# Four graph layers on one core: which nodes make a block, and how their rows are moved

### What is the reference?

```python
edge_index = stack([src, dst])                       # 50000 nodes x 128, 50000 edges
h = maximum(layernorm(x), 0); x = x + L0(h)          # two graph convolutions, weights W1, W2
h = maximum(layernorm(x), 0); x = x + L1(h)          # [h, mean of neighbours] @ W.T + b
h = maximum(layernorm(x), 0); x = x + L2(h)          # two sage convolutions, 128 -> 256 -> 128
h = maximum(layernorm(x), 0); x = x + L3(h)          # messages gelu([h[src], h[dst], weight] @ We1 + be1) @ We2,
                                                     # summed by dst, an update by two products, a layer norm
# every layer: segment_sum(something[src], dst, 50000)
```

### What was edited?

A block is now every fourth node of 512 consecutive ones: node n has place (n >> 2) & 127 in block 4 (n >> 9) + (n & 3). Four such blocks are a superblock, and only the 98 superblocks are ranked, so a group is 512 consecutive nodes of the table, x and out. A group's partition p holds nodes 4p to 4p + 3 in one row of 2 KB (4 KB in the pair table), and every group is loaded or stored by one transfer. The copy of x by rank is gone: its rows are loaded from x itself. The numbers of destination nodes for the gathers of pass 5 are made from block and place by six operations on VectorE, and the cutting of the node numbers has more integer steps than before.

```diff
+W4 = Q4 * P
+FULL = NODES // W4
+REST = (NODES - FULL * W4) // Q4
...
-        x_rank = dram("x_by_rank", [GROUPS, P, W4])
...
         def rows(t, g):
-            return t.rearrange("(g j p) d -> g p j d", j=Q4, p=P)[g]
+            return t[0:(t.shape[0] // W4) * W4, :].rearrange("(g p j) d -> g p (j d)", j=Q4, p=P)[g]
+        def node_rows(t, r):
+            return t[ds(r, W4), :].rearrange("(p j) d -> p (j d)", j=Q4)
...
-            staggered(sp, [(1, store0), (1, by_rank)])
+            staggered(sp, [(1, store0)])
...
             def placed(d, table, buf, ready, done):
...
-                    for j, r in enumerate(spots(g)):
-                        sp.dma_start(table[ds(r, P), :], q(buf[:, b, :])[:, j, :]).then_inc(done[b], 16)
+                    sp.dma_start(node_rows(table, spot(g, FULL)), buf[:, b, :]).then_inc(done[b], 16)
...
             def load2(i, b):
...
-                sp.dma_start(XB[:, b, 0:2 * P], x_rank[g][:, 0:2 * P]).then_inc(in_[b], 16)
...
-                sp.dma_start(XB[:, b, 2 * P:4 * P], x_rank[g][:, 2 * P:4 * P]).then_inc(in_[b], 16)
+                sp.dma_start(XB[:, b, :], node_rows(a["x"], spot(g, FULL - 1))).then_inc(in_[b], 16)
...
             def placed5(i, b):
...
-                for j, r in enumerate(spots(g)):
-                    sp.dma_start(pairs.rearrange("(n k) d -> n k d", k=2)[ds(r, P), :, :], T12[:, b, :, j * P:(j + 1) * P]).then_inc(st[b], 16)
+                sp.dma_start(node_rows(pairs.rearrange("(n k) d -> n (k d)", k=2), spot(g, FULL)), both(b)).then_inc(st[b], 16)
...
             def store6(i, b):
...
-                    sp.dma_start(out[ds(r, P), :], q(T2[:, b, :])[:, j, :]).then_inc(st[b], 16)
+                sp.dma_start(node_rows(out, spot(g, FULL - 1)), T2[:, b, :]).then_inc(st[b], 16)
...
-            for n in range(Q4):
-                for k in range(Q4):
-                    last = mm(ps[2][0:BC, 8 + 2 * n:10 + 2 * n], prec[:, k, n * BC:(n + 1) * BC], pair_in[:, k, :], start=(k == 0), stop=(k == Q4 - 1))
-            last.then_inc(s_ro, 1)
+            mm(ps[2][0:BC, 8:10], prec[:, :], pair_in[:, :], start=True, stop=True).then_inc(s_ro, 1)
...
             for t, lo, hi in ((src_o, slo, shi), (dst_o, dlo, dhi)):
-                link(v.tensor_scalar(cut_i[:], t[:], P - 1, None, ALU.bitwise_and))
-                link(v.tensor_copy(lo[:], cut_i[:]))
-                link(v.tensor_scalar(cut_i[:], t[:], 7, None, ALU.logical_shift_right))
-                link(v.tensor_copy(hi[:, 0:TILES], cut_i[:]))
+                v.tensor_scalar(cut_j[:], t[:], Q4 - 1, None, ALU.bitwise_and)
+                link(v.tensor_scalar(cut_i[:], t[:], 9, 2, ALU.logical_shift_right, ALU.logical_shift_left))
+                link(v.tensor_tensor(cut_i[:], cut_i[:], cut_j[:], ALU.bitwise_or))
+                v.tensor_copy(hi[:, 0:TILES], cut_i[:])
+                link(v.tensor_scalar(cut_j[:], t[:], 2, P - 1, ALU.logical_shift_right, ALU.bitwise_and))
+                link(v.tensor_copy(lo[:], cut_j[:]))
...
             for k in range(Q4):
-                link(v.tensor_scalar(tri[:, :], iota_f[0:BC, 0:BLOCKS], blk[:, k:k + 1], None, ALU.is_gt))
-                link(v.scalar_tensor_tensor(tri[:, :], crow, cntk[:, k:k + 1], tri[:, :], ALU.is_equal, ALU.mult))
-                link(v.scalar_tensor_tensor(prec[:, k, :], crow, cntk[:, k:k + 1], tri[:, :], ALU.is_gt, ALU.add))
+            link(v.tensor_scalar(tri[:, :], iota_f[0:BC, 0:BC], part_f[0:BC, :], None, ALU.is_gt))
+            link(v.scalar_tensor_tensor(tri[:, :], crow, cntk[:, :], tri[:, :], ALU.is_equal, ALU.mult))
+            v.scalar_tensor_tensor(prec[:, :], crow, cntk[:, :], tri[:, :], ALU.is_gt, ALU.add).then_inc(s_pr, 1)
...
+            node, part = (XB[:, k, 0:TILES].bitcast(I32) for k in range(2))
+            v.tensor_scalar(node, dstT[:, :], P - 1, 2, ALU.bitwise_and, ALU.logical_shift_left)
```

More of the change, by code:

```diff
@@ L34 @@
 PAD_NODE = NP - 1
-FULL = NODES // P
-REST = NODES - FULL * P
 STEPS = TILES + BLOCKS
@@ L52 @@
 W4 = Q4 * P
+FULL = NODES // W4
+REST = (NODES - FULL * W4) // Q4
 EPS = 1e-5
 LEADE = 7
-assert STEPS % US == 0 and WINS == GROUPS and TILES == GC * GROUPS and FULL % Q4 == 2
+assert STEPS % US == 0 and WINS == GROUPS and TILES == GC * GROUPS and FULL == GROUPS - 1 and NODES % Q4 == 0
 class Chain:
@@ L166, in program @@
         tab_a = sb("tab_a", [1, WINS, 4], I32)
-        tab_w = sb("tab_w", [1, GROUPS + 6], I32); tab_s = sb("tab_s", [1, BLOCKS], I32); tab_t0 = sb("tab_t0", [1, WINS + 2], I32)
+        tab_w = sb("tab_w", [1, GROUPS + 6], I32); tab_s = sb("tab_s", [1, GROUPS], I32); tab_t0 = sb("tab_t0", [1, WINS + 2], I32)
         six = [sb(f"six{k}", [P, 8 * GC], I32) for k in range(2)]
@@ L191, in program @@
         part_i = tmp("part_i", [P, 1], I32); part_f = tmp("part_f", [P, 1])
-        cut_i = tmp("cut_i", [P, TILES], I32)
+        cut_i = tmp("cut_i", [P, TILES], I32); cut_j = tmp("cut_j", [P, TILES], I32)
         slo = tmp("slo", [P, TILES]); shi = tmp("shi", [P, TILES])
@@ L201, in program @@
         deg = tmp("deg", [P, BLOCKS]); dego = tmp("dego", [P, BLOCKS]); degr = tmp("degr", [P, BLOCKS]); dclamp = tmp("dclamp", [P, BLOCKS])
-        cnt = tmp("cnt", [BC, Q4]); cntk = tmp("cntk", [BC, Q4]); big = tmp("big", [BC, 1])
-        pair_in = tmp("pair_in", [BC, Q4, 2]); rho = tmp("rho", [BC, Q4]); before = tmp("before", [BC, Q4])
+        cnt = tmp("cnt", [BC, Q4]); cntk = tmp("cntk", [BC, 1]); big = tmp("big", [BC, 1]); cum = tmp("cum", [BC, Q4]); tile_id = tmp("tile_id", [BC, Q4])
+        pair_in = tmp("pair_in", [BC, 2]); rho = tmp("rho", [BC, Q4]); before = tmp("before", [BC, Q4])
         before_i = tmp("before_i", [BC, Q4], I32); first = tmp("first", [BC, Q4]); start = tmp("start", [BC, Q4])
-        diag = tmp("diag", [BC, Q4, BC]); blk = tmp("blk", [BC, Q4])
-        tri = tmp("tri", [BC, BLOCKS]); prec = tmp("prec", [BC, Q4, BLOCKS]); perm = tmp("perm", [BC, Q4, BLOCKS])
+        diag = tmp("diag", [BC, BC, Q4]); diag1 = tmp("diag1", [BC, BC]); blk = tmp("blk", [BC, Q4])
+        tri = tmp("tri", [BC, BC]); prec = tmp("prec", [BC, BC]); perm = tmp("perm", [BC, Q4, BLOCKS])
         dT = tmp("dT", [BC, 2, W4]); blkrep = tmp("blkrep", [BC, Q4, P]); nblk = tmp("nblk", [BC, Q4, P])
@@ L266, in program @@
         in_ = pair("rows_loaded"); late = pair("late_loaded")
-        st = pair("table_stored"); sv = pair("state_stored"); sh = pair("turned_stored"); sx = pair("x_copied")
+        st = pair("table_stored"); sv = pair("state_stored"); sh = pair("turned_stored")
         est = pair("messages_stored"); etl = pair("messages_loaded")
@@ L272, in program @@
                "row": [0, 0, 1, 1, 0, 1, 0], "mma": [0, 0, 0, 0, 1, 0, 1], "hid": [0, 0, 0, 0, 1, 0, 1]}
-        TURN = {"in": [64, 0, 32, 16, 16, 16, 32], "late": [0, 0, 0, 0, 16, 0, 16], "st": [16, 64, 64, 64, 64, 64, 64],
+        TURN = {"in": [32, 0, 16, 16, 16, 16, 32], "late": [0, 0, 0, 0, 16, 0, 16], "st": [16] * 7,
                 "sv": [0, 0, 16, 16, 16, 16, 0], "sh": [0, 0, 0, 16, 0, 16, 0]}
@@ L315, in half_of, with both, parts_of @@
             return [banks[:, 5 * W4:7 * W4].rearrange("p (j k d) -> p j k d", j=Q4, k=2)[:, :, k, :]]
-        def parts_of(d, t):
-            return [q(t)[:, 2 * h:2 * h + 2, :] for h in range(2)] if d == 4 else [q(t)]
+        def both(b):
+            return T12[:, b, :, :].rearrange("p k x -> p (k x)")
+        def parts_of(d, b, k):
+            if d == 5:
+                return [both(b).rearrange("p (j k d) -> p j k d", j=Q4, k=2)[:, :, k, :]]
+            t = q(T12[:, b, k, :])
+            return [t[:, 2 * h:2 * h + 2, :] for h in range(2)] if d == 4 else [t]
         block = ctx.enter_context(nc.Block())
@@ L363, in rest @@
             def rest(d):
-                return a["x"][FULL * P:NODES] if d < 6 else out[FULL * P:NODES]
-            x_rows = a["x"][0:(GROUPS - 1) * W4].rearrange("(g j p) d -> g p j d", j=Q4, p=P)
+                return (a["x"] if d < 6 else out)[FULL * W4:NODES].rearrange("(p j) d -> p (j d)", j=Q4)
             def rows_for(free):
@@ L378, in load0 @@
                 stand(sp)
-                if not isinstance(g, int) or g < GROUPS - 1:
-                    for h in range(2):
-                        sp.dma_start(q(XB[:, b, :])[:, 2 * h:2 * h + 2, :], x_rows[g][:, 2 * h:2 * h + 2, :]).then_inc(in_[b], 16)
+                if isinstance(g, int) and g == FULL:
+                    sp.dma_start(XB[0:REST, b, :], rest(0)).then_inc(in_[b], 16)
                     return
-                r0 = (GROUPS - 1) * W4
-                sp.dma_start(q(XB[:, b, :])[:, 0:2, :], a["x"][r0:r0 + 2 * P].rearrange("(j p) d -> p j d", p=P)).then_inc(in_[b], 16)
-                sp.dma_start(q(XB[:, b, :])[0:REST, 2, :], rest(0)).then_inc(in_[b], 16)
+                sp.dma_start(XB[:, b, :], rows(a["x"], g)).then_inc(in_[b], 16)
             def store0(i, b):
@@ L389, in store0, with spot @@
                 stand(sp)
```

(128 more changed lines are left out.)

### Where does the old version spend its time?

How to read it: one execution, slowest core, us unless ns; L and a number is a source line. 1 busy time by engine, 2 the same in 40 slices (tenths; PEclk the granted TensorE clock), 3 DMA queues, 4 the chain that set the end, 5 groups by cost and what they waited for, 6 DMA issues and landing times. The chain is left out here.

```text
span 5524.5 us, 134698 instructions
## 1 busy us (share of the span) xinstructions
PE 4188.2 (76%) x23123; PEld 3139.3 (57%) x23124; DVE 3418.3 (62%) x11963; ACT 2970.6 (54%) x6277; POOL 3079.0 (56%) x3244
## 2 busy tenths in 40 slices
PE   4566777687678886777589999987777547887787
PEld 1124444577666665666467777766666435555555
DVE  6877775454267876888633333336666437777777
ACT  7964554477456664666533333336555426655565
POOL 0006776577754565667653344535456577777771
PEclk9879998899789987888689999999999769899988
DMA  2214554233245554778644444447778646666664
GB/s 76 76 55 130 155 153 132 65 107 109 82 138 154 163 169 141 232 237 245 200 123 131 137 140 142 147 129 228 236 235 247 181 126 204 199 200 200 201 204 140
DMA packets 1061020, 879.45 MB, mean 159 GB/s; under 512 B 134328, under 2 KB 866000, under 8 KB 1060924
## 3 DMA queue, kind: packets, MB, share of 16 engines
q1 hardware_dynamic: 879212, 620.60, 36.9%
q0 software_dynamic: 100352, 180.83, 12.6%
q10 hardware_dynamic: 81360, 77.01, 4.2%
HBM read 491.13 MB, written 412.40 MB: 164 GB/s over the span
## 5 line engine op out<-in xcount | busy, mean ns | idle before, releaser
L1002 PE MATMUL banks<-M,OH 128*128 x9408 | 1466.1, 313 | 368.6 <-POOLq L605 159.4
L1002 PEld LDWEIGHTS banks<-M,OH 128*128 128x128 f32 x9408 | 1314.2, 214 | 429.5 <-issue 401.1
L576 POOL DMA_INDIRECT M<-table_a,six x1176 | 1116.0, 949 | 562.2 <-issue 323.1
L576 POOL DMA_INDIRECT M<-table_b,six x784 | 786.6, 1003 | 701.0 <-PE banks L1002 469.5
L665 ACT ACTIVATE AG<-banks x1176 | 633.3, 589 | 704.6 <-PE banks L1002 671.0
L686 ACT ACTIVATE HO<-H,BI,SC 128x128 f32 (+1 forms) x1176 | 484.1, 482 | 423.7 <-DVE BI L1362 396.9
L571 POOL DMA_INDIRECT edges_by_block<-pack,pos_i x392 | 377.2, 962 | 558.7 <-DVE pos_i L1212 448.5
L665 ACT ACTIVATE T<-banks 128x512 f32<-128x512 f32 (+1 forms) x588 | 295.2, 519 | 507.4 <-PE banks L1030 219.3
L1322 DVE TENSOR_TENSOR OH<-banks,dstrel 128x1024 f32<-128x1024 f32 x392 | 478.4, 1221 | 83.0 <-PE banks L1002 65.2
L576 POOL DMA_INDIRECT M<-table_pairs,dix x392 | 396.1, 1010 | 119.4 <-issue 100.5
L665 ACT ACTIVATE HT<-banks 128x512 f32<-128x512 f32 x686 | 407.2, 594 | 90.8 <-PE banks L920 83.8
(11 more groups left out here) (269 smaller groups left out, 7789.1 us busy)
## 6 DMA issues: line engine op xcount, KB each, us to landing
XB<-state SPq DMA_DIRECT2D x392, 256.0 KB
table_a<-T SPq DMA_DIRECT2D x784, 64.0 KB
state<-T SPq DMA_DIRECT2D x196, 256.0 KB
state<-H SPq DMA_DIRECT2D x196, 256.0 KB
h_turned<-HT ACTq DMA_DIRECT2D x196, 256.0 KB
table_pairs<-T SPq DMA_DIRECT2D x392, 128.0 KB
M<-messages SPq DMA_DIRECT2D x98, 512.0 KB
table_a<-T SPq DMA_DIRECT2D x98, 256.0 KB
```

The source lines that it names most:

```text
L576: nc.gpsimd.indirect_dma_start(out=M[:, slot, :], out_offset=None, in_=table, in_offset=bass.IndirectOffsetOnAxis(ap=idx, axis=0)).then_in ...
L1002: last = mm(banks[:, ds(sums_at[k], P)], OH[:, b * US + k, :], source[:, ds(rows_at[k], P)], start=False, stop=False, skip_group_check=True)
```

### How fast was the old version?

| | us or share |
|---|---|
| median of three runs | 5527.78 us |
| the profiled execution, its span | 5526.32 us, 5524.5 us |
| TensorE matmul busy | 4188.2 us, 76% |
| VectorE busy | 3418.3 us, 62% |
| GpSimd busy | 3079.0 us, 56% |
| ScalarE busy | 2970.6 us, 54% |
| granted TensorE clock, mean | 0.893 |
| transfer queue q1: packets, bytes | 879212, 620.60 MB |
| all packets; under 2 KB | 1061020; 866000 |

### Did it help?

Faster: a run takes 1.8% less time than it did.

The kernel after takes 5425.05 us (median of 8 runs, 5416.94 to 5430.73), the kernel before 5523.28 us beside it (8 runs): a ratio of 0.9821, 95% interval 0.9809 to 0.9832. The profiled execution spans 5426.7 us.

A forecast was written before the change was run, and what follows sets the result against it. The prediction took pass 4 to turn at SyncE's pace, its wait mostly hidden behind TensorE. Pass 4, ranking and borders gave 5528 - 28 - 5 - 15 = 5480 us, between 5440 and 5512 eight times in ten.

The forecast's parts named there:

- SyncE's queue in pass 4: Pass 4: the state's load waits behind four pair-table stores; with one store it goes out roughly 2.3 us earlier.
- only TensorE's 17.4 us in 400 were credited: Pass 4: VectorE's 64.1 us wait hides behind TensorE, so only TensorE's wait counts, over about 600 us: 25 to 30 us.
- the rest stays unchanged: Everything outside pass 4, the ranking and the borders: no change expected; pass 3 called TensorE-bound throughout, pass 5 paced by GpSimd's gathers.
- Setup: Ranking 98 superblocks for 392 blocks: 7 us of comparisons and 5.49 us of sums fall to about 2 us; net 5 us.
- the integer work: Extra integer work on node numbers, set against the ranking's gain: gives back perhaps 5 us.
- Borders: Between passes, each pass waits for its last table stores: three issues fewer at five borders, about 15 us.
- The copy of x ran beside GpSimd's placing of edges: The copy of x that disappears ran while GpSimd placed edges, so its removal buys no time.
- Long rows: Vanishing 512-byte rows lighten the transfer engines, which bound no stage; nothing was credited for it.

### Why was the prediction right in kind and wrong in size?

**The main cause was named: SyncE's queue in pass 4.** The prediction said that the load of the state stands behind four stores to the pair table in the queue of SyncE, which issues them in order, and that one store lets the load go earlier. That is what happened. Before, the four stores held the queue for 2.76 us of a turn (the time for one group of 512 nodes); now one store of the same bytes holds it for 0.34 us, and pass 4, from the first to the last one-hot matrix, fell from 621.6 to 556.4 us. The cause was isolated from both sides. With the store of the kernel after split into eight transfers, its long rows kept, the stores held the queue for 3.97 us and pass 4 took 667.9 us. In the kernel before, with nothing but the order on SyncE changed so that the load no longer waits for the stores of the turn that needs it, pass 4 took 562.1 us and the whole 5463.98 us, 59.8 us of the gain of 98 with no other part of the change. SyncE's load of the group's addresses, ahead of the stores in the same queue, went from 0.69 to 0.28 us at the median; it was not varied by itself.

**The step that failed: of VectorE's wait, only TensorE's 17.4 us in 400 were credited.** The prediction saw VectorE wait 64.1 us in 400 for the load, took this to be mostly hidden behind TensorE, 79% busy, and credited what TensorE waited for VectorE's result: 28 us for pass 4. The walk of pass 4 gave 65.2 us, and the change of order alone 59.5 us. A turn of its middle went from 6.55 to 5.62 us. TensorE's own rows show what was left out. Before, it was busy for 5.05 us of a turn (308.14 us in 400) and idle for 1.50; after, it was busy for 4.69 (333.47 in 400) and idle for 0.93. Its idle time fell by 0.57 us a turn, twice the 0.28 us credited (17.4 in 400), so other gaps of TensorE shrank with the one that was named. Its work, which the prediction took as fixed, fell by 0.36 us a turn, while the granted clock of the stretch rose from 0.94 to 0.98; no run holds the clock fixed, so how much of the 0.36 us is the clock's stays open. Busy 79% with gaps was no proof that TensorE set the turn. Nor did all of VectorE's wait come back: in front of the sum that needs the load it stood 107.5 us of 400 before (64.1 under the load's name, 37.3 under ScalarE's) and 45.2 us after, which is 1.13 us less in a turn that became 0.93 us shorter. The last six turns of the pass took 10 us back (8.31 us each for 6.71); no run was made for that.

**A second step that failed: pass 1 was not in the sum.** It gave 27.4 us, under the sentence that the rest stays unchanged. SyncE did wait there, 108.5 us of 400, so its queue looked harmless. Yet splitting the single store into four, rows kept, took the walk of pass 1 from 582.7 back to 602.7 us (608.7 before), while a single store with short rows left it at 587.1 us: the number of transfers matters here too. The gain stands in the turns of over 6.6 us, 30 of the middle 84 before and 12 after, which follow stretches with TensorE at 1.2 GHz: what they take beyond the other turns fell from 42 us (30 times 1.39) to 15 us (12 times 1.21), as much as the pass gained, and the granted clock of pass 1 rose from 0.90 to 0.96. Doubling TensorE's transposes in the kernel before cut the stretches from 31 to 14 without touching SyncE, but pass 1 fell only from 608.7 to 602.8 us, with the added work in every turn. So the clock's part in it is likely, but not shown to be all, and why fewer transfers mean fewer such stretches stays open.

**Setup: right direction, too little.** Forecast 5 us, measured 13.7 us to the first gather, 10.7 of them to the first scatter of edges (437.7 to 427.0 us). The sums of the ranking took 0.49 us for 5.49, and the three comparisons are made once at 98 columns (0.32 us the last) instead of four times at 392 (0.63 us). The mis-sized term is the integer work, for which 5 us were given back: the longer cutting of node numbers was hidden, since the first step of the ranking still starts at 379.05 us, for 379.54 before. Another 3.6 us went between the last scatter and the first gather (68.7 to 65.1 us) and have no run of their own.

**Borders: about half.** The prediction forecast 15 us for three issues fewer at five borders, a microsecond for each; a store of the kernel before took 0.5 to 0.7 us of the queue. From the last one-hot matrix of a pass to the first gather of the next, the five borders fell from 206.2 to 197.5 us together, 8.7 us. With the stores split they took 207.3 us again. The number is not sharp: the kernel before with its transposes doubled in pass 1 took 211.2 us.

**What was rightly left out.** The copy of x ran beside GpSimd's placing of edges, which took 502.2 us before and 502.8 after from its first to its last scatter; its removal bought nothing there. Pass 0, pass 2, pass 3 and pass 5 moved by 0.2, 3.0, 1.5 and 5.2 us. Long rows were rightly kept out of the main sum: a single store that lands in pieces of 512 bytes made the whole 5444.38 us, 19 us above the change itself.

The Trainium skill, "DMA: Bandwidth & Descriptors", section Specifications, gives 512 bytes as the least transfer for full line rate. The run that lands in pieces of that size agrees nearly: in pass 4 its transfer engines were busy for 0.86 of the time at 271 GB/s, for 0.82 at 278 GB/s with long rows. The Trainium skill, "Trainium Kernel Development and Optimization", section Key Constraints, says that issuing from several engines saves only the issuing sequencer's time. No run here spread the stores over engines, but that time was itself the matter, 2.76 us of a turn of 6.55.

### What carries over to other kernels?

Look at the issuing queue as at an engine: add up what its transfers take in a turn, with the register steps between them, and see what stands behind them; here a store held the queue for 0.34 to 0.7 us, and the longest was not the one that moved most. Before changing a layout to get fewer transfers, try the order: putting the needed load ahead of the stores gave 59.8 of the 98 us with one line. And when a wait lies on an engine that is not the busiest, do not discount it to what the busiest engine waits: here that promised 0.28 us of a turn, the rows in front of the waiting instruction, whatever they name, lost 1.13 us, and the turn became 0.93 us shorter. The work of the busiest engine is not fixed either: here it fell from 5.05 to 4.69 us a turn, while the granted clock rose from 0.94 to 0.98.

### What was not expected of the hardware?

- The issue of a transfer by SyncE hardly grew with its rows: 0.34 us for 128 rows of 4 KB, 0.39 us for 1024 pieces of 512 bytes. More transfers of fewer rows cost more: eight of 16 partitions took 3.97 us, 0.31 us for each issue and 0.18 us between two. The four stores of 128 KB to the pair table before were issued in 0.54 us each, though those of 64 KB in pass 1 took 0.34 us; why was not tried.
- TensorE's load of 16 registers took 1382 ns at the median in pass 1 with seven SyncE transfers to a turn, 1332 ns with six and 1106 ns with three. With TensorE's own transposes doubled and seven transfers it took 1459 ns. In pass 4 the two do not go together: 1518 ns before and 1523 ns after, with three transfers fewer. Why was not tried.
- In a pass whose turns are otherwise even (5.8 us), the clock made a pattern: nearly every stretch at half clock came with one turn of 6.7 to 7.7 us, and their number fell from 31 to 12 in 84 turns with fewer transfers on another queue.
- Two passes became longer, and no run was made for either. The walk of pass 2 went from 538.8 to 546.8 us, and took 547.1 and 547.5 us in the two runs that start from the kernel after. Pass 5 became 5.2 us longer; one of its two gathers went from 1010 to 1032 ns in the mean (396.1 to 404.6 us in all).
